# ViT tower on one Trainium2 core: the cast of the next image's rows moved between ACT's two kinds of square roots

## Chip, core and metric

One core of one Trainium2 chip runs the whole program. The metric is device time in microseconds (us) of one execution. Instructions are issued in order on each engine: PE (TensorE matmul; PEld is its weight load), DVE (VectorE), ACT (ScalarE), POOL (GpSimd), and SP (SyncE), which only issues DMAs here (SPq). Engines wait for each other by semaphores that the program writes out by hand.

## The reference, cut to what matters

64 images of 3 x 224 x 224 go through a patch embedding with a layer norm, an attention whose matrices are diagonal per channel, and a feed-forward layer whose hidden features are chosen per image:

```python
p = patches of 16 x 16 x 3                       # (64, 196, 768)
h = layernorm(p @ w_tok + b_tok) * gamma + beta  # (64, 196, 192)
z = layernorm(h)
q, k, v = z @ w_qkv                              # 12 heads of 16 channels
q, k = q / |q|, k / |k|                          # norms over the 196 tokens, per channel
attn = q * kT / (N + q * sum_k)                  # elementwise per channel and token
h = h + ((v * kT) * attn) @ w_attn + b_attn
z = layernorm(h)
mask = the 768 of 3072 features that a router picks from mean(z)
h = h + (relu(z @ w_mfc.T) * mask) @ w_ffn.T
```

## The kernel before, in words

The program has a first loop over the 64 images (embedding, first norm, attention, the pooled mean), a middle part that chooses the features, and a second loop over the images (the feed-forward layer). The change is in the first loop.

`over_images` writes each engine's loop out as steps n = 0, 1, 2, ...; in step n an engine works on several images at once, each at another stage: `on(k)` says that image n - k exists, and p = n % 2 chooses one of two buffers. The order inside a step is the order of issue on that engine.

One image passes through these pieces (line numbers are those of the profile):

- SP loads the image's rows from memory into `patches` (`load_x`, L405, six DMAs, shown as `arena`), once the image two before has been split by POOL; later it moves some planes inside SBUF (`move_planes`, L411, `work<-work`).
- ACT casts the rows to f16, the high half (`high_x`, L595, 128x1568). It waits for the load and for `embed_done` of the image two before.
- POOL subtracts that from the rows, which gives the low half (`low_x`, L504, 128x1568, both inputs in SBUF).
- PE multiplies both halves with the embedding weights in two halves of the image (L1206 to L1210); the second half ends with `embed_done`.
- DVE takes statistics (L793) and aggregates them (L804, `mv`); ACT takes the square roots of the variances (`sqrt_of_var`, L577 and L578, `sd`); DVE inverts them and makes the shifts (L813, L815, `ln`) and normalises (L824, `z`); POOL applies gamma and beta (`affine`, L494 and L497); ACT writes the second norm's rows (`normalise_h1`, L586, `hn`). Three norms of three different images share one L804, one pair of square roots and one L815 in a step; so L577 waits for the L804 of the step.
- PE transposes `hn` (L1218, L1220); ACT and DVE split it (L609, L898, L900); PE makes q, k, v (L1228 to L1234).
- ACT sums q and k and their squares (`attention_sums`, L629 to L641); POOL multiplies them (`sum_products`, L518 and L520); ACT takes the square roots (`attention_roots`, L649 and L651); POOL makes the denominators (`denominators`, L528 and L530); DVE inverts them (L847, `coef`) and makes the attention's output (`attention_result`, L852 to `yT_a` and L854 to `yT_b`: `vq` times `coef` times `k2`, all in SBUF).
- PE projects (`project`, L1265 and L1266); it waits for `yT` and for `keep_pooled` (L877, L878) of an earlier image. DVE adds the residual (`add_attention`, L865, `fresh`), which releases PE's pooled mean (L1277), which PE issues between the two halves of an embedding; DVE keeps the norm's factors (`keep_ln`, L872, a copy inside SBUF).
- In every second step a chunk of the feed-forward table is also made: PE L1286 and L1287, ACT L616 to L618 (`high_tab`), DVE three times L917 (`low_tab`, the first two with both inputs in SBUF).

POOL's step is, in this order:

```python
if on(0): low_x(n, p)
if on(3): affine(n - 3)
if on(8): copy_fresh(n - 8, p)
if on(6): sum_products(n - 6); denominators(n - 6)
```

and DVE's step begins with `attention_result` and `add_attention`, goes on with the statistics, L804, `attention_products` (L841, L842, `vq`), `low_hnT`, `keep_pooled`, `low_tab`, the inversion, L824, and ends with `keep_ln`.

Of the kernel before, what the change touches and what calls it, by code (L numbers as in the profile page):

```python
# [39 lines left out]
def vit_tower(nc, x, w_tok, b_tok, gamma, beta, w_qkv, w_attn, b_attn, w1, w2, w_mfc, w_ffn, out):  # L40
# [38 lines left out]
    with ctx:  # L79
# [253 lines left out]
        LAG1 = 8  # L333
        LAG2 = 4

        def over_images(eng, unroll, lag, body, after=None):

            for n in range(B + lag):
                body(n, n % unroll, n // unroll, lambda k, n=n: 0 <= n - k < B)
                if after and n in after:
                    after[n]()

        def at_least(eng, s, value):

            if not isinstance(value, int) or value > 0:  # L350
                eng.wait_ge(s, value)

        def by_pairs(p):

            return patches[p][0:KX, :, 0:JH].rearrange("p t (a k) -> p a t k", k=2)
# [215 lines left out]
        def _(act):  # L571
            def sqrt_of_var(c):

                act.wait_ge(ln_mv, c)

                at_least(act, ln_rs, c - 1)
                nc.scalar.activation(sd[0:HALF, 0, :], mv[0:HALF, 0, :, 1], ACT.Sqrt, bias=eps[0:HALF, 0:1])  # L577
                nc.scalar.activation(sd[0:HALF, 1:3, :], mv[0:HALF, 1:3, :, 1], ACT.Sqrt,  # L578
                                     bias=eps[0:HALF, 1:2]).then_inc(ln_sd, 1)

            def normalise_h1(m, c):
                act.wait_ge(ln_ready, c)

                at_least(act, hnT_done, m)
                for h in range(2):
                    last = nc.scalar.activation(hn[0:HALF, h, :], image(m)[:, h, :], ACT.Identity,  # L586
                                                scale=ln[0:HALF, 1, h, 0:1], bias=ln[0:HALF, 1, h, 1:2])
                last.then_inc(hn_ready, 1)

            def high_x(n, p):  # L590

                act.wait_ge(x_in[p], 32 * C_IN * (n // 2 + 1) if isinstance(n, int) else (n - p) * (16 * C_IN) + 32 * C_IN)

                at_least(act, embed_done, n - 1)
                nc.scalar.activation(x_h[0:KX, p, :, :, :], by_pairs(p), ACT.Copy).then_inc(x_h_ready, 1)  # L595
# [8 lines left out]
            def copy_hnT(m):  # L604
                act.wait_ge(hnT_done, m + 1)

                at_least(act, qkv_done, m)

                nc.scalar.activation(hnT_h[:, :, :].rearrange("p k t -> p (k t)"), ps[:, TRN, 0:2 * N], ACT.Copy,  # L609
                                     scale=S_HN).then_inc(hnT_h_ready, 1)  # L610

            def high_tab(c):
                act.wait_ge(tabT_done, c + 1)

                at_least(act, tab_out, 16 * c)
                nc.scalar.activation(tab_rows[:, 0:P], wm_in[:, 0:P], ACT.Copy, scale=S_MFC)  # L616
                nc.scalar.activation(tab_rows[:, 2 * P:2 * P + EB], wm_in[:, P:E], ACT.Copy, scale=S_MFC)
                nc.scalar.activation(tab_rows[:, 2 * E:3 * E], ps[0:CHUNK, TAB, 0:E], ACT.Copy,  # L618
                                     scale=S_FFN).then_inc(tab_h_ready, 1)

            def attention_sums(m, p):
                act.wait_ge(qkv_done, m + 1)

                at_least(act, vq_ready, m)
                at_least(act, sqsk_ready, m)
                at_least(act, roots_in_ready, m)
                at_least(act, roots_ready, m)
                at_least(act, y_ready, m - 1)
                nc.scalar.activation(q_s[:, 0, :], ps[:, QK_A, 0:N], ACT.Identity, accum_out=sums[:, 0, 0:1])  # L629
                nc.scalar.activation(q_s[0:EB, 1, :], ps[0:EB, QK_B, 0:N], ACT.Identity,  # L630
                                     accum_out=sums[0:EB, 0, 1:2])
                nc.scalar.activation(act_junk[:, 0, :], ps[:, QK_A, N:2 * N], ACT.Identity,
                                     accum_out=sums[:, 1, 0:1])

                nc.scalar.activation(act_junk[0:EB, 3, :], ps[EB:2 * EB, QK_B, 0:N], ACT.Identity,
                                     accum_out=sums[0:EB, 1, 1:2]).then_inc(sums_ready, 1)
                nc.scalar.activation(act_junk[:, 1, :], ps[:, QK_A, 0:N], ACT.Square, accum_out=squares[:, 0, 0:1])
                nc.scalar.activation(act_junk[0:EB, 2, :], ps[0:EB, QK_B, 0:N], ACT.Square,
                                     accum_out=squares[0:EB, 0, 1:2])
                nc.scalar.activation(k2[:, p, 0, :], ps[:, QK_A, N:2 * N], ACT.Square, accum_out=squares[:, 1, 0:1])  # L640
                nc.scalar.activation(k2[0:EB, p, 1, :], ps[EB:2 * EB, QK_B, 0:N], ACT.Square,  # L641
                                     accum_out=squares[0:EB, 1, 1:2]).then_inc(squares_ready, 1)

            def attention_roots(m):
                act.wait_ge(roots_in_ready, m + 1)
                act.wait_ge(squares_ready, m + 1)

                at_least(act, denom_ready, m)
                nc.scalar.activation(roots[:, 0, :], roots_in[:, :], ACT.Sqrt, scale=float(N * N))  # L649

                nc.scalar.activation(roots[:, 1, :], squares[:, 1, :], ACT.Sqrt,  # L651
                                     scale=(S_HN * S_QKV) ** 2).then_inc(roots_ready, 1)
# [24 lines left out]


            def step1(n, p, i, on):
                if on(0):  # L680
                    high_x(n, p)
                if on(5):
                    copy_hnT(n - 5)
                if on(6):
                    attention_sums(n - 6, p)
                if p == 1 and on(3):
                    high_tab(i - 1)
                if on(2) or on(8):
                    sqrt_of_var(n - 1)
                if on(4):  # L690
                    normalise_h1(n - 4, n - 1)
                if on(6):
                    attention_roots(n - 6)

            over_images(act, 2, LAG1 + 1, step1, after={1: high_wq, 2: copy_w2T})


            act.wait_ge(router_done, 1)
# [776 lines left out]
```

## Time and profile before

| what | value |
|---|---|
| median of 3 runs | 1283.19 us (1281.23 to 1283.23) |
| the profiled execution, its own time | 1280.94 us |
| its span in the profile | 1279.1 us |
| PE, PEld busy in the span | 1080.9 us (85%), 1008.6 us (79%) |
| DVE, ACT, POOL busy | 958.3, 781.5, 806.4 us (75%, 61%, 63%) |
| first loop, steady part | about 85 to 575 us |
| middle part | about 640 to 760 us |
| second loop | about 760 to 1279 us |

The profile is of one execution. Busy time is a union of an engine's instructions; a row of a timeline gives the start, the duration, the engine, the line, the operation, output and input, and in brackets the idle time of the engine just ahead of it with what ended it. Matmuls are pipelined, so their ends are modelled.

### The profile page before, as it was taken

The numbers are of one execution on the slowest core, as the hardware profiler recorded it, in microseconds if no ns is written. First come the engines' busy times: TensorE is split into PE (matmuls) and PEld (weight loads), VectorE is DVE, ScalarE is ACT, GpSimd is POOL, SyncE is SP. The second block draws the span as 40 slices with busy tenths as digits, with TensorE's granted clock in tenths as the row PEclk, the third lists the DMA queues.
The fourth block names the chain that finished last, engine by engine and source line by source line (L and its number), as shares of the span: only waits on it lengthen the run. The fifth ranks groups of instructions, "written<-read, shape, count | busy, mean of one in ns | idle before, by whom it ended". The sixth has DMA issues, their size and how long they took to land.

```text
span 1279.1 us, 35708 instructions
## 1 busy us (share of the span) xinstructions
PE 1080.9 (85%) x12640; PEld 1008.6 (79%) x12640; DVE 958.3 (75%) x3118; ACT 781.5 (61%) x2300; POOL 806.4 (63%) x953
## 2 busy tenths in 40 slices
PE   0689999999999999997731139999999999999998
PEld 0588888888888888886611139999999999899998
DVE  2457887777787778777468977877878778787784
ACT  2367777777777777775337415555555555555554
POOL 3457777777777777773100047777777777777773
PEclk9889999999999999998655559999999999999999
DMA  6786777777777677740000025555555555555553
GB/s 132 174 189 161 176 186 171 172 185 175 172 174 187 169 175 185 175 129 7 1 1 1 0 65 165 167 168 171 166 169 167 169 167 170 172 163 169 168 168 112
DMA packets 167749, 185.25 MB, mean 145 GB/s; under 512 B 30795, under 2 KB 149046, under 8 KB 167574
## 3 DMA queue, kind: packets, MB, share of 16 engines
q1 hardware_dynamic: 142998, 107.47, 34.9%
q0 software_dynamic: 24576, 75.52, 20.3%
q8 instruction: 101, 1.65, 0.6%
q14 instruction: 74, 0.61, 0.2%
HBM read 158.93 MB, written 14.35 MB: 135 GB/s over the span
## 4 chain that ended last, share of the span: by engine, by line
issue 26%; POOL 25%; PE 14%; DVE 13%; ACT 10%; DMA 6%; SPq 3%; DVEq 0%; ACTq 0%; POOLq 0%
POOL arena L560 24%; DMA arena<-ffn_table,index 5%; DVE stats L793 3%; PE ps L1265 2%; PE ps L1228 2%; PE ps L1266 2%; SPq L405 1%; ACT hn L586 1%; PE ps L1231 1%; DVE fresh L865 1%; DVE tab_rows L917 1%; PE ps L1229 1%; PE ps L1230 1%; PE ps L1233 1%; DVE mv L804 1%
## 5 line engine op out<-in xcount | busy, mean ns | idle before, releaser
L560 POOL DMA_INDIRECT arena<-ffn_table,index x384 | 395.8, 1031 | 228.2 <-issue 222.1
L504 POOL TENSOR_TENSOR work<-arena,work 128x1568 f16<-128x1568 f32 x64 | 203.6, 3181 | 98.1 <-ACT work L595 98.1
L749 ACT ACTIVATE work<-ps 128x392 f16<-128x392 f32 x192 | 95.5, 497 | 191.7 <-PE ps L1234 151.1
L1428 PE MATMUL ps<-arena,work 128*98 128x192 f16 x768 | 189.4, 247 | 10.7 <-DVE work L1149 9.1
L1208 PE MATMUL ps<-wtok_h,work 128*98 128x192 f16 x768 | 192.6, 251 | 0.0
L1210 PE MATMUL ps<-wtok_h,work 128*98 128x192 f16 x768 | 192.6, 251 | 0.0
L1209 PE MATMUL ps<-wtok_l,work 128*98 128x192 f16 x768 | 192.6, 251 | 0.0
L1430 PE MATMUL ps<-arena,work 128*98 128x192 f16 x768 | 188.9, 246 | 0.0
L1429 PE MATMUL ps<-arena,work 128*98 128x192 f16 x768 | 188.9, 246 | 0.0
L741 ACT ACTIVATE work<-ps 128x768 f16<-128x768 f16 x192 | 148.7, 809 | 28.1 <-PE ps L1401 25.8
L1127 DVE TENSOR_TENSOR index<-groups_f,ps 32x6 uint32<-32x6 f32 x256 | 38.8, 151 | 101.4 <-DMA arena<-ffn_table,index 98.5
L595 ACT ACTIVATE work<-arena 128x1568 f16<-128x1568 f32 x64 | 98.0, 1531 | 24.3 <-DMA arena<-in_x_dram 17.3
L586 ACT ACTIVATE hn<-resid,ln 98x192 f32<-98x192 f32 x128 | 63.1, 539 | 81.1 <-DVE ln L815 81.1
L1428 PEld LDWEIGHTS ps<-arena,work 128*98 128x98 f16 x768 | 95.1, 124 | 16.8 <-issue 15.7
L1149 DVE SCALAR_TENSOR_TENSOR work<-ps,work 128x392 f16<-128x392 f32 x192 | 98.5, 561 | 9.2 <-ACT work L749 6.8
L1208 PEld LDWEIGHTS ps<-wtok_h,work 128*98 128x98 f16 x768 | 98.6, 128 | 0.0
L1209 PEld LDWEIGHTS ps<-wtok_l,work 128*98 128x98 f16 x768 | 98.3, 128 | 0.0
L1210 PEld LDWEIGHTS ps<-wtok_h,work 128*98 128x98 f16 x768 | 98.3, 128 | 0.0
L1265 PE MATMUL ps<-wp_a,yT_a 128*98 128x192 f32 x256 | 68.3, 350 | 34.8 <-DVE pooled_b L878 34.8
L1231 PE MATMUL ps<-hnT_h,work 128*128 128x196 f16 x384 | 95.9, 250 | 0.0
L1228 PE MATMUL ps<-hnT_h,work 128*128 128x196 f16 x384 | 95.5, 249 | 0.0
L1230 PE MATMUL ps<-hnT_h,work 128*128 128x196 f16 x384 | 95.3, 248 | 0.0
(229 smaller groups left out, 3607.4 us busy)
## 6 DMA issues: line engine op xcount, KB each, us to landing
arena<-in_x_dram SPq DMA_DIRECT2D x384, 196.0 KB, 3.9
work<-work SPq DMA_DIRECT2D x192, 49.0 KB, 2.0
out_dram<-fresh SPq DMA_DIRECT2D x64, 147.0 KB
arena<-ffn_table,index POOLq DMA_INDIRECT x384
ffn_table<-tab_rows SPq DMA_DIRECT2D x32, 144.0 KB, 4.2
wm_in<-in_L_ffn_w_mfc_dram SPq DMA_DIRECT2D x32, 72.0 KB, 3.4
wf_a<-in_L_ffn_w_proj_dram SPq DMA_DIRECT2D x32, 48.0 KB, 3.2
wf_b<-in_L_ffn_w_proj_dram SPq DMA_DIRECT2D x32, 24.0 KB, 3.1
```

The lines of the kernel that those rows point to most:

```text
L504: pool.tensor_tensor(x_l[0:KX, p, :, :, :], by_pairs(p), x_h[0:KX, p, :, :, :], ALU.subtract).then_inc(x_l_ready, 1)
L560: pool.indirect_dma_start(gathered[g][:, s, :], None, table, bass.IndirectOffsetOnAxis(index[g % 2][:, s:s + 1], 0)).then_inc(rows_in[g], 16)
L741: nc.scalar.activation(wT[:, s, :, :, :].rearrange("p a k f -> p (a k f)"), ps[:, WT[s % 2], :].bitcast(F16)[:, 0:6 * P], ACT.Copy).then_i ...
L1208: nc.tensor.matmul(o, x_h[:, p, j // 2, half, j % 2], wtok_h[:, j, :], start=False, stop=False)
L1209: nc.tensor.matmul(o, x_h[:, p, j // 2, half, j % 2], wtok_l[:, j, :], start=False, stop=False)
L1210: last = nc.tensor.matmul(o, x_l[:, p, j // 2, half, j % 2], wtok_h[:, j, :], start=False, stop=(j == JM - 1))
L1228: nc.tensor.matmul(o, w_high, hnT_h[:, 0, :], start=True, stop=False)
L1230: nc.tensor.matmul(o, w_low, hnT_h[:, 0, :], start=False, stop=False)
L1231: nc.tensor.matmul(o, w_last, hnT_h[:, 1, :], start=False, stop=False)
L1428: nc.tensor.matmul(o, hid_h[:, s, half], w_high, start=(s == 0), stop=False)
L1429: nc.tensor.matmul(o, hid_h[:, s, half], w_low, start=False, stop=False)
L1430: last = nc.tensor.matmul(o, hid_l[:, s, half], w_high, start=False, stop=(s == SLOTS - 1))
```

## The change

In ACT's first loop the cast `high_x` of the next image (n + 1, the other buffer) is issued after the square roots of the variances and before the attention's roots; the attention's roots are issued before `normalise_h1` instead of after it. The first image is cast ahead of the loop, and the two pieces of set-up that were hung on steps 1 and 2 hang on steps 0 and 1. Nothing is added or removed, and no other engine's program is touched.

```diff
             def step1(n, p, i, on):
-                if on(0):
-                    high_x(n, p)
                 if on(5):
                     copy_hnT(n - 5)
                 if on(6):
...
                     high_tab(i - 1)
                 if on(2) or on(8):
                     sqrt_of_var(n - 1)
+                if on(-1):
+                    high_x(n + 1, 1 - p)
+                if on(6):
+                    attention_roots(n - 6)
                 if on(4):
                     normalise_h1(n - 4, n - 1)
-                if on(6):
-                    attention_roots(n - 6)
-
-            over_images(act, 2, LAG1 + 1, step1, after={1: high_wq, 2: copy_w2T})
+
+            high_x(0, 0)
+            over_images(act, 2, LAG1 + 1, step1, after={0: high_wq, 1: copy_w2T})
```

## Rows read from the trace of the kernel before

**Rows 1.** Busy time by engine, first loop's steady part; clock, DMA share, GB/s last.

```profile
82.00:575.00 493.00, 473.03 (x4793) 436.92 (x4792) 388.15 (x1616) 377.00 (x1455) 358.95 (x455) 1.00 0.72 173
```

**Rows 2.** Waits from 100 to 500 us: total us, times, longest us.

```profile
PE ps L1265 <- DVE pooled_b L878: 17.0, 24, 1.5
```

**Rows 3.** Timeline of ACT from 313.9 us, a step with the table's chunk.

```profile
313.90 0.28 ACT L577 ACTIVATE sd<-mv,eps 98x2 f32<-98x2 f32 x1
314.09 0.29 ACT L578 ACTIVATE sd<-mv,eps 98x4 f32<-98x4 f32 x1
...
316.22 0.19 ACT L649 ACTIVATE roots<-roots_in 128x2 f32<-128x2 f32 x1
...
316.41 1.53 ACT L595 ACTIVATE work<-arena 128x1568 f16<-128x1568 f32 x1
```

**Rows 4.** Timeline of POOL at 300.8 us.

```profile
300.82 3.19 POOL L504 TENSOR_TENSOR work<-arena,work 128x1568 f16<-128x1568 f32 x1 [0.98 <-ACT work L595]
```

**Rows 5.** Timeline of DVE from 317.3 us.

```profile
317.28 0.42 DVE L852 SCALAR_TENSOR_TENSOR yT_a<-vq,coef,k 128x196 f32<-128x196 f32 x1
...
317.95 0.54 DVE L865 TENSOR_TENSOR fresh<-ps,resid 98x384 f32<-98x384 f32 x1
...
320.48 0.51 DVE L804 BATCH_NORM_AGGREGATE mv<-stats 98x2 f32<-98x6 f32 x6 [0.17 <-DVE stats L793]
...
322.24 0.14 DVE L878 COPY pooled_b<-ps 64x1 f32<-64x1 f32 x1
```

**Rows 6.** Timeline of POOL from 575 us, after the last `low_x`.

```profile
575.07 0.20 POOL L530 TENSOR_TENSOR denom<-denom,roots 128x2 f32<-128x2 f32 x1
575.22 1.00 POOL L494 TENSOR_TENSOR z<-z,gam 98x384 f32<-98x384 f32 x1
576.29 1.02 POOL L497 TENSOR_TENSOR resid<-z,bet 98x384 f32<-98x384 f32 x1
```

**Rows 7.** Timeline of DVE in the same stretch.

```profile
575.50 0.93 DVE L852 SCALAR_TENSOR_TENSOR yT_a<-vq,coef,k 128x196 f32<-128x196 f32 x1
576.36 1.17 DVE L854 SCALAR_TENSOR_TENSOR yT_b<-vq,coef,k 64x196 f32<-64x196 f32 x1
577.45 0.54 DVE L865 TENSOR_TENSOR fresh<-ps,resid 98x384 f32<-98x384 f32 x1
```

**Rows 8.** All L530: duration in ns (least, median, most), first and last start.

```profile
L530 POOL TENSOR_TENSOR denom<-denom,roots x64: 194/195/197, 81.8 to 630.1; 128x2 f32<-128x2 f32 x64
```

**Rows 9.** Timeline of POOL near the loop's start, each right behind another POOL instruction.

```profile
54.55 1.04 POOL L494 TENSOR_TENSOR z<-z,gam 98x384 f32<-98x384 f32 x1
...
56.63 3.12 POOL L504 TENSOR_TENSOR work<-arena,work 128x1568 f16<-128x1568 f32 x1
```

**Rows 10.** Timeline of DVE near the loop's start, and from 590.7 us.

```profile
51.95 3.73 DVE L917 SCALAR_TENSOR_TENSOR tab_rows<-wm_in,tab_rows 96x128 f16<-96x128 f32 x2 [1.03 <-ACT tab_rows L618]
...
56.08 3.69 DVE L815 SCALAR_TENSOR_TENSOR ln<-mv,ln 98x6 f32<-98x6 f32 x1
...
590.73 0.42 DVE L917 SCALAR_TENSOR_TENSOR tab_rows<-wm_in,tab_rows 96x128 f16<-96x128 f32 x2 [0.20 <-ACT tab_rows L618]
...
592.42 0.16 DVE L872 COPY ffn_ln<-ln 98x4 f32<-98x4 f32 x1
```

**Rows 11.** Timeline of PE from 302 us, and at 590.7 us.

```profile
302.07 0.85 PE L1277 MATMUL ps<-ffn_ln,fresh 98*128 98x1 f32 x8
...
304.38 0.25 PE L1210 MATMUL ps<-wtok_h,work 128*98 128x192 f16 x1
...
590.67 0.58 PE L1265 MATMUL ps<-wp_a,yT_a 128*98 128x192 f32 x1 [2.98 <-DVE pooled_b L878]
```

**Rows 12.** Busy time by engine right after that wait; columns as in rows 1.

```profile
590.00:594.00 4.00, 3.33 (x13) 2.88 (x14) 2.76 (x13) 2.23 (x10) 1.11 (x4) 0.59 0.16 43
```

**Rows 13.** Timeline of SP's DMA issues from 306.3 us.

```profile
306.28 4.79 SPq L405 DMA_DIRECT2D arena<-in_x_dram  x6
```

**Rows 14.** DMA issues by line: count, size of each, median us to landing.

```profile
arena<-in_x_dram SPq DMA_DIRECT2D x384, 196.0 KB, 3.9
```

## The prediction

> **What bounds the kernel now.** I read the busy times by stage first: in the steady part of the first loop PE is busy 473 of 493 us at full clock, 2.4 GHz [rows 1], so the most that any reordering can win there is some 20 us of 1281. The waits say where those 20 us are: PE stands still ahead of the projection L1265, in every second step, 24 times and 17.0 us between 100 and 500 us [rows 2]. It waits for DVE, and the chain that ended last shows why: DVE's step starts when POOL's denominators (L530) are ready, those wait for ACT's roots, and the roots stand behind `normalise_h1`, which waits for DVE's inversion. So the loop is a ring through DVE, PE, ACT and POOL. Its pace: from the first L530 to that of image 57, 82.0 to 575.3 us, 57 images take 493.3 us, 8.65 us each [rows 6, 8].
>
> The reader should see two more things. ACT has free time between its square roots of variances (over at 314.38) and the attention's roots (316.22) [rows 3], part of which is a wait for `ln`; this the change fills. And `low_x` on POOL stands idle 0.98 us until the cast L595 is done [rows 4]; today this delay comes after every L530, and DVE's L852 and L854 run within it.
>
> **What the change moves.** Nothing is added; all costs are of order. I call the end of L530 of one image D and count from it.
>
> What it gives, if nothing else stirs. In a step with the table's chunk, L578 starts 0.19 after L577 [rows 3], so the cast can start at 314.28. It takes 1.53 us and overlaps the next instruction by some 0.09 (as L577 of 0.28 does: 0.19 to its neighbour [rows 3]), 1.44 in all: roots at 315.72 instead of 316.22. That is 0.50 us for two images.
>
> What it costs. With the cast ahead of the roots, the next image's `low_x` is already released when POOL finishes L530. POOL then goes straight on to it. Where something behind L530 was ready, that is at the loop's end, where no `low_x` is left, it started 0.05 us before L530's end (575.22 against 575.27) [rows 6]. There DVE's L852 started at 575.50, into the running L494, and took 0.93 us, ending 0.21 after it; normally it takes 0.42 [rows 5, 7]. L854 started into L497 and ended 0.22 after that (577.53 against 577.31) [rows 6, 7]. Near the loop's start L815, a tiny instruction, started at 56.08 and ended at 59.77, as `low_x` ended (59.75) [rows 9, 10]. So a DVE instruction with two inputs in SBUF stands still while a POOL instruction that reads SBUF runs. After the change every L852 meets a `low_x` of 3.19 us [rows 4] that began 0.28 us earlier. It is the price that I take; the present trace hides it because POOL is waiting for the cast.
>
> Step by step after D = 0: `low_x` from -0.05 to 3.13. L852 wants 0.23, ends 0.21 after it, 3.34. L494 comes back to back (-0.05) and takes 1.04 where a DVE instruction got in ahead of it [rows 9]: 3.08 to 4.12. That one gets in there is what the two L917 show, which with 3.73 us from 51.95 end 55.68, 0.09 after L494's end: the second alone waited for L494 [rows 9, 10]. L854 then ends 0.22 after L494, 4.34, and L865 starts 0.08 ahead of that [rows 7]: 4.26. Now it is L852 + 0.67 [rows 5], D + 0.90. So DVE is 3.36 us late in each image.
>
> From there the ring closes over ACT. L804 ends 3.04 after L865 starts (320.99 - 317.95) [rows 5]: 7.30. Its signal to ACT 0.05 (an estimate, near the 0.07 from L494's end to the start of L497, which waits for it [rows 6]), the two square roots 0.38 [rows 3]: 7.73. The cast 1.44: roots at 9.17. From the roots' start to L530's end is 0.83 today (316.22 to L852 less 0.23, 317.05) [rows 3, 5]: 10.00. The step is 10.00 us where it was 8.65. It has a collision for images 0 to 56 (image 57's next `low_x` would be that of image 64): 57 x 1.35 = +77 us.
>
> What else moves, costed at nothing. *The cast's other waits.* `embed_done` of the image two before: L865 ends at 4.80, PE's L1277 waits for it, from there to the end of the embedding is 2.56 [rows 11], so about 7.5, just ahead of 7.73; without this cover every us on PE would be one on the step. The rows from memory: a load's issues now end 7.06 us after the `low_x` before it (311.07 against 304.01) and land 3.9 later [rows 4, 13, 14], some 11 in all; the next cast of that buffer comes 14.6 later (10.00 + 7.73 - 3.13). SP's moves and table DMAs only start earlier against their users. *`normalise_h1`* goes behind the roots; PE has the projection and q, k, v ahead of its transposes, and without these the price is at most the 1.84 us between 314.38 and 316.22. *PE* is no bound: 8.3 us an image [rows 1] of 10.0. *The set-up*: ACT's copies come ahead of the first square roots instead of behind them; at three images I take nothing, bounds 3 us either way (a third of a step). *The last images* have no cast and stay.
>
> Sum: 1280.94 (the profiled execution, 2.3 under the median and near the lowest) + 77 = **1358 us**.
>
> The bounds of the hold, which the trace shows in other shapes only. Low: L854 slips in with L852, then L865 starts at 3.59, the step is 9.33, +39: 1320. High: POOL doesn't let DVE in between; L815, waiting since 56.08, was passed by the `low_x` that began at 56.63 right behind another POOL instruction [rows 9, 10]. Then L852 waits for L494, L854 for L497, L865 starts at 5.35, the step is 11.09, +139: 1420. I take the middle, since the boundary behind a `low_x` is that of the L917.
>
> **Rivals.**
>
> *Faster: DVE isn't held.* The ring is then shorter by 0.50 us for two images; PE's wait of 17.0/24 = 0.71 us would allow that [rows 2]. 57 images: -14, 1267 us. It decides if the hold costs L852 and L854 together under some 0.25 us an image; for it speaks only that L852 to L854 show no hold in the loop now, against it rows 7. Chance 0.06; that the two cancel, 0.02.
>
> *The copy L872 is held too.* It is the last of DVE's step. L878 starts 4.29 after L865 [rows 5], at 8.55, L917 after some 0.06, L872 1.69 later [rows 10]: 10.30 in the steps with the table's chunk, while the next `low_x` starts at 9.95. If held, it gets the place at `low_x`'s end, L852 falls behind L494 and L854 behind L497: L865 1.09 later in 28 images, +31, 1389 us. No row shows this copy under a long POOL instruction. The Trainium skill, "SBUF — State Buffer", section "Who interferes with whom", says that copies can run in a mode that uses both of DVE's ports and then contend with GpSimd as two-input instructions do, whoever starts first keeping the ports for its whole length; by that rule L872 stands still here, and the time is that of this rival. The rows neither confirm nor refute it. Chance 0.20.
>
> *The clock falls.* PE's gap ahead of the projection becomes about 1.2 us in each image (7.5 to L878's end, 8.69). Gaps of up to 1.5 left the clock at full speed [rows 1, 2]; one of 2.98 was followed by 0.59 of it, mostly the 1.2 GHz level [rows 11, 12]. If PE ran at the lower level through the pooled mean and the half embedding, these 2.56 us [rows 11] would double, `embed_done` would come at 10.0 and the step be 12.3; in a part of the images that gives 1380 to 1440. Chance 0.09.
>
> *The hold at its low or high bound*: 1320, chance 0.07; 1420, chance 0.06.
>
> **How the numbers follow.** The step of 10.00 us has the rest, 0.50, and gives 1358. Left out of the range are the cases with no hold (0.08), the low bound (0.07) and the upper half of the falling clock (0.04): 1330 to 1421. About 0.2%, 2.6 us, is what a measurement of this kernel can tell from no change. Faster 0.06, same 0.02, slower 0.92.
>
> **What would show it.** Right: L852 at about 3.1 us and L854 at about 1.1 in nearly every image, `low_x` starting within 0.1 of L530's end, 10.0 us from L530 to L530, PE about 80% busy there. L852 still at 0.42 would overturn the forecast; a step of 11 in every second image, with L872 at 3 us, would be the copy; a granted clock under 1.00 between 100 and 600 us the third rival. Wrong I could also be through `embed_done`, which comes only 0.2 us ahead of the cast.

## The result and the profile after

The changed kernel takes 1423.38 us (median of four runs, 1415.18 to 1424.73) against 1283.13 us for the kernel before on the same chip: 1.108 times as long, interval [1.104, 1.113]. The forecast was 1358 us in a range of 1330 to 1421. The direction and the main mechanism, `low_x` holding DVE's attention output, came as forecast. A second hold and the falls of TensorE's clock behind it were not in the sum, and the time lies 2 us outside the range.

The profiled execution took 1424.73 us with a span of 1422.9. From the first L530's end to that of image 57, 57 steps now take 630.8 us, 83.86 to 714.7, instead of 493.2: 137.6 of the 143.8 us by which the span grew. The loop's start has 1.8 and the rest of the program 4.4. So everything is to be explained in the steady part of the first loop.

In the new file the lines of DVE and PE stand one higher: yT_a is L853, yT_b L855, the residual L866, the copy L873, the pooled mean L1278, the projection L1266, `pooled_b` L879, the last embedding matmul L1211. Lines of ACT and POOL have kept their numbers.

Of the page, the busy times and the row of granted clock by slices; the first loop is the first half of the slices, and the 8s among its 9s show that the clock was not full all through:

```profile
PE 1144.6 (80%) x12640; PEld 1056.4 (74%) x12640; DVE 1136.2 (80%) x3118; ACT 784.4 (55%) x2300; POOL 809.5 (57%) x953
...
PEclk9789989899999998989886555799999999999999
```

DVE has 178 us more of busy time with the same instructions. Busy time that grows without new work is time in which instructions stand still while they count as running. The steady part by engine, columns as in [rows 1], and after it the waits from 100 to 500 us, as in [rows 2]:

```profile
84.00:714.00 630.00, 530.93 (x4759) 478.58 (x4757) 564.72 (x1605) 378.06 (x1453) 361.08 (x453) 0.91 0.57 135
```

```profile
PE ps L1278 <- DVE fresh L866: 32.6, 26, 2.1
PE ps L1266 <- DVE pooled_b L879: 31.4, 25, 1.6
```

The granted clock is 0.91 instead of 1.00. PE waits at two places where it had one: ahead of the projection, as before, and new ahead of the pooled mean, which needs DVE's residual.

**A step as it was forecast.** ACT, then POOL, then DVE of one step (answers to [rows 3 to 5]):

```profile
313.80 0.29 ACT L578 ACTIVATE sd<-mv,eps 98x4 f32<-98x4 f32 x1
313.99 1.53 ACT L595 ACTIVATE work<-arena 128x1568 f16<-128x1568 f32 x1
315.41 0.20 ACT L649 ACTIVATE roots<-roots_in 128x2 f32<-128x2 f32 x1
...
316.06 0.20 POOL L530 TENSOR_TENSOR denom<-denom,roots 128x2 f32<-128x2 f32 x1
316.21 3.17 POOL L504 TENSOR_TENSOR work<-arena,work 128x1568 f16<-128x1568 f32 x1
319.34 1.12 POOL L494 TENSOR_TENSOR z<-z,gam 98x384 f32<-98x384 f32 x1
320.53 1.01 POOL L497 TENSOR_TENSOR resid<-z,bet 98x384 f32<-98x384 f32 x1
...
316.29 0.17 DVE L848 RECIPROCAL coef<-denom 128x2 f32<-128x2 f32 x1 [0.69 <-POOL denom L530]
316.49 3.11 DVE L853 SCALAR_TENSOR_TENSOR yT_a<-vq,coef,k 128x196 f32<-128x196 f32 x1
319.52 1.15 DVE L855 SCALAR_TENSOR_TENSOR yT_b<-vq,coef,k 64x196 f32<-64x196 f32 x1
320.60 0.54 DVE L866 TENSOR_TENSOR fresh<-ps,resid 98x384 f32<-98x384 f32 x1
```

The reader should see that `low_x` starts 0.05 us before L530 ends, that yT_a of 0.42 us now takes 3.11 and ends with `low_x`, and that yT_b then ends with L494. The residual starts 4.34 us after L530's end (forecast 4.26). Where the clock stays full, steps of this kind measure 10.04 to 10.09 us, three of them 10.3 to 10.4; the forecast was 10.00. (The step shown is longer, 12.04, as the clock falls at 321.3.) The reciprocal L848, which reads one tensor in SBUF, starts under the same `low_x` and isn't held: 0.17 us.

**A step as it was not forecast.** POOL and DVE 86 us later, in a step with the table's chunk, where DVE's step is longer:

```profile
401.92 0.20 POOL L530 TENSOR_TENSOR denom<-denom,roots 128x2 f32<-128x2 f32 x1
402.07 3.17 POOL L504 TENSOR_TENSOR work<-arena,work 128x1568 f16<-128x1568 f32 x1
405.19 1.00 POOL L494 TENSOR_TENSOR z<-z,gam 98x384 f32<-98x384 f32 x1
406.27 1.02 POOL L497 TENSOR_TENSOR resid<-z,bet 98x384 f32<-98x384 f32 x1
...
402.42 2.84 DVE L873 COPY ffn_ln<-ln 98x4 f32<-98x4 f32 x1
405.36 1.05 DVE L853 SCALAR_TENSOR_TENSOR yT_a<-vq,coef,k 128x196 f32<-128x196 f32 x1
406.34 1.17 DVE L855 SCALAR_TENSOR_TENSOR yT_b<-vq,coef,k 64x196 f32<-64x196 f32 x1
407.43 0.54 DVE L866 TENSOR_TENSOR fresh<-ps,resid 98x384 f32<-98x384 f32 x1
```

Here the copy of the norm's factors, 4 numbers a partition and 0.16 us of work, comes to DVE after `low_x` has begun and stands still for 2.84 us. It takes the place at `low_x`'s end that yT_a had, so yT_a waits out L494 and yT_b L497. The residual starts 5.36 us after L530's end, 1.02 later than in the other step. Such a step is 11.01 to 11.03 us where the clock stays full (one is 11.24); the one shown ends in a fall of the clock and takes 11.44. By the table of instructions (least, median, most in ns), the copy is normally short; 20 of the 57 images have it long. The other eight steps with a chunk are the loop's first and seven right behind a step that a fall of the clock had lengthened.

```profile
L873 DVE COPY ffn_ln<-ln x64: 156/160/2873, 103.5 to 783.2; 98x4 f32<-98x4 f32 x64
```

**And what follows it.** PE across the same step, the two gaps in brackets, and the busy times by engine around them (columns as in [rows 1]):

```profile
400.97 0.54 PE L1266 MATMUL ps<-wp_a,yT_a 128*98 128x192 f32 x2 [1.29 <-DVE pooled_b L879]
...
408.12 0.90 PE L1278 MATMUL ps<-ffn_ln,fresh 98*128 98x1 f32 x8 [1.39 <-DVE fresh L866]
```

```profile
406.00:410.00 4.00, 2.61 (x30) 2.41 (x29) 3.68 (x10) 2.51 (x15) 2.02 (x5) 1.00 0.43 123
410.00:417.00 7.00, 6.18 (x31) 4.96 (x30) 6.32 (x20) 3.07 (x7) 3.84 (x4) 0.51 0.57 125
417.00:423.00 6.00, 6.00 (x68) 5.66 (x67) 4.97 (x20) 4.00 (x21) 2.58 (x5) 1.00 0.46 117
```

After the second gap the granted clock is at about half, the 1.2 GHz level, and then full again. All 20 images with a held copy have the two gaps, 1.28 to 1.64 and 1.35 to 1.41 us, some 7 us apart. A fall follows 12 of them; in the other 8, with gaps of the same sizes, the clock stays full. Seven more falls come two steps behind one of these, at a gap of 2.1 to 2.3 us ahead of the pooled mean. Where such a fall lies over the half embedding, its end comes too late for the next cast, and the cast waits on the ring itself, which it does in no undisturbed step:

```profile
326.02 1.53 ACT L595 ACTIVATE work<-arena 128x1568 f16<-128x1568 f32 x1 [1.87 <-PE ps L1211]
```

Between 100 and 600 us the cast waits so 13 times, 15.0 us in all. Behind the loop's start, steps touched by a fall measure 11.2 to 12.5 us. Between the first L530 and image 57's, 118 us pass at the lower level.

**The account.** 57 steps of 10.06 us would be 573.4; the 20 held copies add 20 x 0.97 = 19.4; 38.0 of the measured 630.8 remain. The steps that a fall of the clock touches are 38.3 us longer by this count; outside them the last of the 57 steps, which has no cast in it, is 1.4 us shorter, and four steps of 0.2 to 0.35 us more nearly make that up. So, from the forecast: 1358 + 3.4 (10.06 for 10.00) + 19.4 (copy) + 38.0 (clock) + 6.2 (start and the rest of the program) = 1425, the profiled execution's 1424.7.

### The profile page after: what moved, and what is told of

Read it like the earlier page. It is cut to its first block, busy times and chain, and to the rows that moved or that the text cites. A ratio compares the mean times of both kernels' runs of the same rounds, so it can differ in the third digit from the quotient of the medians.

```text
span 1422.9 us, 35708 instructions
## 1 busy us (share of the span) xinstructions
PE 1144.6 (80%) x12640; PEld 1056.4 (74%) x12640; DVE 1136.2 (80%) x3118; ACT 784.4 (55%) x2300; POOL 809.5 (57%) x953
## 4 chain that ended last, share of the span: by engine, by line
POOL 30%; issue 25%; DVE 19%; PE 13%; DMA 5%; ACT 5%; SPq 2%; DVEq 0%; ACTq 0%; POOLq 0%
POOL arena L560 21%; POOL work L504 5%; DMA arena<-ffn_table,index 5%; DVE ffn_ln L873 4%; DVE stats L794 4%; DVE yT_b L855 2%; POOL z L494 2%; POOL resid L497 2%; PE ps L1266 1%; DVE mv L805 1%; PE ps L1278 1%; PE ps L1267 1%; ACT work L595 1%; PE ps L1211 1%; PE ps L1209 1%
## 5 line engine op out<-in xcount | busy, mean ns | idle before, releaser
L1211 PE MATMUL ps<-wtok_h,work 128*98 128x192 f16 x768 | 203.3, 265 | 0.0
L1210 PE MATMUL ps<-wtok_l,work 128*98 128x192 f16 x768 | 203.2, 265 | 0.0
L1209 PE MATMUL ps<-wtok_h,work 128*98 128x192 f16 x768 | 202.9, 264 | 0.0
L853 DVE SCALAR_TENSOR_TENSOR yT_a<-vq,coef,k 128x196 f32<-128x196 f32 x64 | 141.1, 2205 | 2.2
L528 POOL TENSOR_TENSOR denom<-roots,sqsk 128x2 f32<-128x2 f32 x64 | 12.6, 196 | 212.8 <-ACT roots L651 212.8
L609 ACT ACTIVATE hnT_h<-ps 128x392 f16<-128x392 f32 x64 | 31.8, 497 | 175.1 <-PE ps L1221 175.1
L1266 PE MATMUL ps<-wp_a,yT_a 128*98 128x192 f32 x256 | 80.2, 401 | 59.5 <-DVE pooled_b L879 58.5
L1278 PEld LDWEIGHTS ps<-ffn_ln,fresh 98*128 98x128 f32 (+1 forms) x512 | 59.1, 180 | 65.2 <-issue 63.3
L1278 PE MATMUL ps<-ffn_ln,fresh 98*128 98x1 f32 (+1 forms) x512 | 63.0, 236 | 54.9 <-DVE fresh L866 54.1
L1211 PEld LDWEIGHTS ps<-wtok_h,work 128*98 128x98 f16 x768 | 105.3, 137 | 0.0
L1210 PEld LDWEIGHTS ps<-wtok_l,work 128*98 128x98 f16 x768 | 105.1, 137 | 0.0
```

What stands on the lines that cost most here:

```text
L853: nc.vector.scalar_tensor_tensor(out=yT_a[:, p, :], in0=vq[:, p, 0, :], scalar=coef[:, 0:1], in1=k2[:, p, 0, :], op0=ALU.mult, op1=ALU.mult)
L1209: nc.tensor.matmul(o, x_h[:, p, j // 2, half, j % 2], wtok_h[:, j, :], start=False, stop=False)
L1210: nc.tensor.matmul(o, x_h[:, p, j // 2, half, j % 2], wtok_l[:, j, :], start=False, stop=False)
L1211: last = nc.tensor.matmul(o, x_l[:, p, j // 2, half, j % 2], wtok_h[:, j, :], start=False, stop=(j == JM - 1))
L1278: last = nc.tensor.matmul(o, fresh[0:HALF, p, h, chans], ffn_ln[0:HALF, bass.ds(m, 1), h, 0], start=(h == 0), stop=(h == 1))
```

## The experiments

The theory after the result: `low_x` right behind L530 holds DVE's attention output (some 77 us); in steps with the table's chunk it holds the copy too (20 us); the copy's hold opens PE's second gap, and in some of the steps with two gaps the clock falls (38 us). Its rivals: that the copy's hold has the clock as its cause and not the other way round, that the falls come from the one gap ahead of the projection that all steps have, and that it isn't the overlap with `low_x` that costs, but the new order on ACT itself. Four kernels (the overlap taken away, the copy moved, the fill with the copy moved, the four pieces) ran beside the kernel before at 1282.97 us (median of 13 runs), the other four beside it at 1282.57 (of 7).

**The overlap taken away.** POOL's `low_x` waits also for the attention's output of the step, so DVE has it behind it when `low_x` starts:

```diff
             def low_x(n, p):
                 pool.wait_ge(x_h_ready, n + 1)
+                at_least(pool, y_ready, n - 6)
```

> The changed order on ACT is kept; POOL's low_x of an image waits for one more semaphore, y_ready, so it starts only when L853 and L855 (yT_a, yT_b) of the step before it are done, as it did by chance before the change. Theory (the loss is the hold of yT by low_x, and what follows from it): L853 and L855 back at 0.42 and 0.41 us in nearly every image, the clock at full speed through the first loop, the ring shorter than before by the 0.5 us per two images that the order gives: 8.3 to 8.45 us an image, 1262 to 1272 us. Rival (the order itself costs, through later normalised rows or a cast that waits): the time stays over 1400 us. Third (hold and gain cancel): 1283.

Measured: 1278.15 us (1274.2 to 1280.98), 0.9958 [0.9942, 0.9973]. L530 and `low_x` in the trace:

```profile
305.20 0.20 POOL L531 TENSOR_TENSOR denom<-denom,roots 128x2 f32<-128x2 f32 x1
306.51 3.18 POOL L505 TENSOR_TENSOR work<-arena,work 128x1568 f16<-128x1568 f32 x1 [1.12 <-issue]
```

yT_a and yT_b are back at 0.42 and 0.41 us, the granted clock from 83 to 569 us at 1.00, and the whole loss is gone (145 us less than the changed kernel), with the new order on ACT kept. So the cost is the overlap and what hangs on it, not the order of ACT's work as such. The time is above what was expected: the step is 8.53 us. A wait that was costed at nothing is in the trace, of the cast for the rows from memory. It comes 18 times between 100 and 500 us:

```profile
ACT work L596 <- DMA arena<-in_x_dram: 12.5, 18, 2.0
```

The likely reading is that `low_x` is later in the step, so the load behind it is too, while the cast is earlier: a load that had slack no longer has it. How much of the difference this wait makes was not measured by itself.

**The copy taken out of the way.** `keep_ln` is issued ahead of the normalisation of the embedding, so it is over when `low_x` starts; all else is as in the changed kernel:

```diff
+                if on(7):
+                    keep_ln(n - 7, n)
                 if on(1):
                     normalise_embedded(n - 1, 1 - p, n)
-                if on(7):
-                    keep_ln(n - 7, n)
```

> The changed kernel, with DVE's copy L873 (keep_ln) issued ahead of L825 (normalise_embedded) instead of behind it, so that it is over before low_x starts. Theory (20 of the 57 steps are longer by 1 us since this copy is held by low_x like an instruction with two inputs in SBUF): no copy over 1 us, L853 held for 3.1 us in all of the 57 images instead of 37, no steps of 11.0 us, those left are 10.05 and the ones in which the clock fell: 20 us less at least, 1385 to 1403 us, the more the fewer falls. Rival (the long steps all come from the clock): 1420 us as before, with the same falls.

Measured: 1363.54 us (1360.65 to 1364.44), 1.062 [1.059, 1.065], less than was expected, and within 6 us of the forecast's 1358. The copy, yT_a and the window without the loop's first steps:

```profile
L873 DVE COPY ffn_ln<-ln x64: 169/170/172, 99.1 to 722.5; 98x4 f32<-98x4 f32 x64
```

```profile
110.00:655.00 545.00, 463.72 (x4535) 416.85 (x4534) 517.04 (x1532) 356.67 (x1379) 345.67 (x432) 1.00 0.61 147
...
403.57 0.17 DVE L873 COPY ffn_ln<-ln 98x4 f32<-98x4 f32 x1
404.74 3.12 DVE L853 SCALAR_TENSOR_TENSOR yT_a<-vq,coef,k 128x196 f32<-128x196 f32 x1
```

yT_a is held in all 57 images (median 2.87 us), the copy in none, and the step is 10.10 us. The granted clock is 1.00 over the window although PE waits ahead of the projection more often than in the changed kernel:

```profile
PE ps L1266 <- DVE pooled_b L879: 49.6, 39, 1.6
```

PE's gap ahead of the pooled mean is small here (12.7 us in 28 waits from 110 to 655 us), 0.41 in the place of the 1.39 above:

```profile
413.78 0.54 PE L1266 MATMUL ps<-wp_a,yT_a 128*98 128x192 f32 x2 [1.64 <-DVE pooled_b L879]
419.96 0.90 PE L1278 MATMUL ps<-ffn_ln,fresh 98*128 98x1 f32 x8 [0.41 <-DVE fresh L866]
```

So here the gap ahead of the projection, with a small one beside it, doesn't bring the clock down, and in the changed kernel the copy's hold comes first and the clock after it. That the clock would keep falling here was the miss in what was expected.

**The gaps filled, copy out of the way.** The kernel above, and PE does 15 matmuls whose results nobody reads, at the two places where it waits:

```diff
+                if on(0) and on(8):
+                    for _ in range(3):
+                        nc.tensor.matmul(ps[0:HALF, EMB[p], E:2 * E], bias_rows[:, :], btok[:, :],
+                                         start=True, stop=True)
                 if on(8):
                     pool_tokens(n - 8, p)
                 if on(0):
                     embed(n, p, 1)
+                if on(0) and on(6):
+                    pe.wait_ge(vq_ready, n - 4)
+                    pe.wait_ge(squares_ready, n - 4)
+                    for _ in range(12):
+                        nc.tensor.matmul(ps[0:HALF, V_AB, 0:E], bias_rows[:, :], btok[:, :],
+                                         start=True, stop=True)
                 if on(6):
                     project(n - 6, p)
```

> As e2_keep_first, and PE gets idle matmuls where it waited: 3 ahead of the pooled mean and 12 ahead of the projection, 98x192 each, into PSUM columns that are written again before they are read. The result doesn't change; the matmuls keep PE busy. Theory (the rest of the loss over the forecast is the clock, which falls because of PE's gaps): granted clock 1.00 from 110 to 640 us, all steps at 10.0 to 10.1 us, 1350 to 1368 us, the forecast's 1358. Rival (the falls follow from something else, or cost nothing): the time of e2_keep_first or more, since 15 matmuls are added.

Measured: 1366.24 us (1364.29 to 1372.01), 1.065 [1.061, 1.069]. There was no fall left to win back, and by itself the fill costs about 3 us. That makes it a fair probe for the next run.

**The gaps filled, copy where it was.** The changed kernel and the same 15 matmuls:

> The changed kernel with its copy L873 where it was, and PE's 15 idle matmuls of e3_keep_fill in the steps. It parts the copy's own hold from the clock's falls. Theory (the copy's hold is worth 1.0 us in each second step, and the rest of the long steps is the clock, which falls in PE's gaps): granted clock 1.00 from 110 to 640 us, the copy held in 25 to 28 images, steps alternating 10.06 and 11.03, 57 x 10.55 = 601 us in place of 631: 1390 to 1400 us. Rival (the falls cost nothing of their own): 1415 us or more. Other rival (the clock alone, the copy costs nothing): 1363 us.

Measured: 1394.28 us (1390.83 to 1396.38), 1.086 [1.084, 1.088], as expected. The window and the copy:

```profile
110.00:685.00 575.00, 533.97 (x5392) 490.98 (x5391) 540.40 (x1547) 361.75 (x1401) 343.55 (x435) 0.99 0.58 141
```

```profile
L873 DVE COPY ffn_ln<-ln x64: 157/160/3106, 102.5 to 754.9; 98x4 f32<-98x4 f32 x64
```

The copy is held in 21 images, the steps are 10.06 and 11.03 us, and in the window the clock falls at five places only, shortly. Only PE's program differs from the changed kernel's: 29 us come back. The copy's hold stays and costs by itself what the account says: 57 x 10.06 + 21 x 0.97 = 593.8 of this kernel's 602.6 us; the rest lies in the first steps and around the five falls. The kernel with the same fill and the copy out of the way takes 28 us less (1366.24): the 20 us of the held copies and what is left of the falls.

**`low_x` in four pieces.** The changed kernel, with four instructions of 128x392 for the one of 128x1568:

```diff
-                pool.tensor_tensor(x_l[0:KX, p, :, :, :], by_pairs(p), x_h[0:KX, p, :, :, :],
-                                   ALU.subtract).then_inc(x_l_ready, 1)
+                for a in range(0, JH // 2, 1):
+                    part = slice(a, a + 1)
+                    last = pool.tensor_tensor(x_l[0:KX, p, part, :, :], by_pairs(p)[:, part], x_h[0:KX, p, part, :, :],
+                                              ALU.subtract)
+                last.then_inc(x_l_ready, 1)
```

> The changed kernel, with low_x issued as four instructions of 128x392 instead of one of 128x1568, back to back. Theory (the hold lasts as long as the one POOL instruction, and DVE gets in at its end): a piece takes some 0.86 us; L853 ends at about 1.0 us after L530's end, L855 at about 1.9, so 2.4 us earlier than in the changed kernel; a step of about 9.3 us, no or few falls of the clock, 1300 to 1330 us. Rival (POOL keeps the port over instructions that follow back to back): as the changed kernel, 1423 us.

Measured: 1296.49 us (1294.37 to 1298.82), 1.011 [1.008, 1.014], a little under the range.

```profile
302.55 0.19 POOL L533 TENSOR_TENSOR denom<-denom,roots 128x2 f32<-128x2 f32 x1
302.70 3.85 POOL L506 TENSOR_TENSOR work<-arena,work 128x392 f16<-128x392 f32 x4
302.98 0.87 DVE L856 SCALAR_TENSOR_TENSOR yT_a<-vq,coef,k 128x196 f32<-128x196 f32 x1
303.77 1.09 DVE L858 SCALAR_TENSOR_TENSOR yT_b<-vq,coef,k 64x196 f32<-64x196 f32 x1
```

The overlap is as complete as in the changed kernel, the work is the same, and the four pieces take 0.68 us more than the one. Yet yT_a waits 0.87 us in place of 3.11 and yT_b 1.09: each waits for the end of the piece that runs, and 127 us of the 140 come back. What costs is the length of the one instruction that runs at the other engine, not the amount of its work.

**Each half of the change alone.** First the cast early, the attention's roots behind `normalise_h1` as before:

```diff
                 if on(-1):
                     high_x(n + 1, 1 - p)
-                if on(6):
-                    attention_roots(n - 6)
                 if on(4):
                     normalise_h1(n - 4, n - 1)
+                if on(6):
+                    attention_roots(n - 6)
```

> One part of the change alone: the cast of the next image stands between the two kinds of roots, but the attention's roots stay behind normalise_h1, as before. Theory (the early release of low_x is what costs): yT_a held for 3 us in 57 images, the ring longer than in the changed kernel by normalise_h1 and its wait for ln, 10.9 to 11.4 us a step, the copy over before low_x starts and so not held: 1415 to 1470 us, by how often the clock falls. Rival (it is the later normalised rows that cost): near 1283 us.

Measured: 1446.09 us (1442.95 to 1448.52), 1.127 [1.125, 1.130], as expected.

```profile
L853 DVE SCALAR_TENSOR_TENSOR yT_a<-vq,coef,k x64: 421/3110/3315, 80.5 to 794.8; 128x196 f32<-128x196 f32 x64
```

The early cast alone makes the whole hold. With the roots later, L530 and `low_x` come after the copy, which is never held; but the ring is longer (steps of 10.92 and 11.43 us without a fall), and 117 us pass at half clock. PE's waits from 100 to 500 us are again two large ones:

```profile
PE ps L1278 <- DVE fresh L866: 42.8, 28, 2.3
PE ps L1266 <- DVE pooled_b L879: 32.6, 30, 1.6
```

So a held copy is one way to come to two such gaps, and to the falls, and not the only one.

Then the roots ahead of `normalise_h1` in the kernel before, the cast where it was:

```diff
+                if on(6):
+                    attention_roots(n - 6)
                 if on(4):
                     normalise_h1(n - 4, n - 1)
-                if on(6):
-                    attention_roots(n - 6)
```

> The other part alone: the kernel before with attention_roots ahead of normalise_h1, the cast at the start of the next step as before. Theory: low_x is released by the cast, which now ends after normalise_h1, some 2.5 us behind the roots, so yT_a and yT_b run at 0.42 and 0.41; but low_x, affine, copy_fresh, sum_products (5.97 us on POOL), roots, normalise_h1 and cast make a ring of 8.7 us: 1283 to 1290 us. Rival (the later normalised rows cost): over 1300 us.

Measured: 1292.59 us (1290.76 to 1295.17), 1.008 [1.007, 1.010], a little over the range.

```profile
L852 DVE SCALAR_TENSOR_TENSOR yT_a<-vq,coef,k x64: 421/423/1119, 83.5 to 642.5; 128x196 f32<-128x196 f32 x64
```

```profile
POOL work L504 <- ACT work L595: 86.5, 45, 2.5
ACT roots L649 <- POOL roots_in L520: 84.0, 44, 2.5
```

No hold in these 57 images, and no gain: ACT reaches the roots before POOL has made their input and stands there, with the cast queued behind it; POOL in turn waits for the cast, both in about every step (400 us / 8.85 = 45). That is the ring which was expected at 8.7 us a step. It measures 8.85, where the kernel before has 8.65, and 57 x 0.20 = 11 us is the loss of 10; what in the ring takes the 0.15 us more wasn't followed.

**Roots, then cast, then `normalise_h1`, with `low_x` behind the attention's output.** The one order that the runs so far leave as a gain:

```diff
-                if on(-1):
-                    high_x(n + 1, 1 - p)
                 if on(6):
                     attention_roots(n - 6)
+                if on(-1):
+                    high_x(n + 1, 1 - p)
                 if on(4):
                     normalise_h1(n - 4, n - 1)
...
                 pool.wait_ge(x_h_ready, n + 1)
+                at_least(pool, y_ready, n - 6)
```

> A version that may beat both: on ACT the attention's roots first, then the cast of the next image, then normalise_h1; on POOL low_x waits for y_ready as in e1_lowx_after_y. Theory: no hold, denominators earlier by the cast's 1.44 us in half of the steps, PE nearly the bound: 8.3 to 8.45 us a step, 1262 to 1276 us. Rival (the loads of the rows set the pace, as ACT's waits for them in e1_lowx_after_y hint): 1276 to 1283 us.

Measured: 1264.59 us (1261.81 to 1267.79), 0.987 [0.985, 0.989], 1.3% less than the kernel before. The steady part:

```profile
81.00:555.00 474.00, 468.25 (x4771) 433.76 (x4770) 370.67 (x1613) 375.90 (x1455) 359.26 (x455) 1.00 0.75 180
```

PE is busy 468 of 474 us at full clock. The step is 8.32 us, and yT_a 0.42: the 20 us that the first view of the kernel before put as the most that any order could win are nearly all there (18 us). The cast's wait for the rows, 21 times and 14.5 us from 83 to 569 us in the first experiment, is down to a single one of 0.5 us.

## Why the prediction was wrong

**What held.** `low_x` starts 0.05 us before L530's end; yT_a takes 3.11 us (forecast about 3.1), yT_b 1.15 (about 1.1); DVE gets in at `low_x`'s end, as the choice between the two bounds had it; the ring closes over the statistics and ACT. The step so made is 10.06 us against 10.00, and the kernel in which nothing else happens takes 1363.5 us against 1358. The overlap and what hangs on it are shown as the cause by the run that takes it away and by the one that shortens `low_x`'s instructions. PE's share was put at about 80%; undisturbed it is 463.72 of 545, 85%.

**The step that failed is that the copy at DVE's end isn't held.** The sum took the copy L872 at nothing. Among the rivals the prediction worked its hold out, place and mechanism, with the residual 1.09 us later (measured 1.02), and gave it 0.20, since no row showed this copy under a long POOL instruction. The lack of a row is no evidence against. The rows near it pointed both ways: L815 of [rows 10], two inputs and as tiny, took 3.69 us, while in the kernel before the statistics of a single tensor in SBUF run in 0.34 to 0.36 us, 112 of these 128 inside a `low_x`:

```profile
L793 DVE BATCH_NORM_STATS2 stats<-fresh x128: 341/352/364, 95.1 to 637.9; 98x6 f32<-98x192 f32 x128
```

So the number of inputs alone didn't settle it; the copy was held, and the statistics and the reciprocal L848 were not. The Trainium skill, "SBUF — State Buffer", section "Who interferes with whom", states that copies can contend with GpSimd as two-input instructions do, and that whoever starts first keeps the ports for the length of its instruction. The traces agree: the copy took 2.84 us where it alone takes 0.16. That rule should have been the case, and the bare row's silence the rival.

**The second part of the same step: rivals priced as if only one could happen.** This part is the larger one. The held copy was priced at +31 us with a full clock (20 of 57 images in place of 28; 19 us by the account), the falling clock by itself with its gap ahead of the projection. But the copy's hold makes DVE's residual late, PE's pooled mean waits for the residual, and this second gap was in no step of the prediction. The two gaps in one step are 1.29 and 1.39 us; each alone is of a size that [rows 1, 2] show at full clock, and the kernel with the copy out of the way keeps it with 1.3 to 1.6 us ahead of the projection and 0.41 ahead of the pooled mean. Twelve of the twenty images with both are followed by a fall, and the falls cost more (38 us) than the held copies that open the second gap (19 us). Filling PE's gaps gives back 29 us.

**`embed_done`**, named as the thin cover, gave way just so: never in an undisturbed step, 13 times where the clock had fallen.

**Left open.** What decides which step the clock falls in isn't settled: in the changed kernel 8 of the 20 images with both gaps kept it full. Nor are two gaps needed. In the kernel with the fill and the copy where it was, a gap ahead of the pooled mean is left, 28.1 us in 27 waits from 110 to 685 us; the clock fell after five of them, 1.13 to 1.39 us long and each ten steps (105.8 us) after the last, and not after others of 1.12 to 1.33. Whether the gaps' sum, their place in the step or something else decides was not tried.

## What to carry to other kernels

Moving an instruction earlier on one engine releases what waits for it on another: ask which short instructions of DVE will then lie under a long one of POOL, copies in SBUF among them, and count the whole queue's shift for each. When a rival makes an engine late, price the other rivals again with that lateness in place, the clock above all; consequences add up and don't exclude each other. The early start can be kept if the long instruction is made to wait for the short ones (1264.59 us) or is cut into pieces (1296.49 us).

## What the runs showed of the hardware

A copy of 98x4 numbers, one input, stood still for 2.84 us under a POOL instruction that reads SBUF, as one with two inputs does. Other instructions with one input in SBUF weren't held: the reciprocal L848 took 0.17 us under `low_x`, the statistics L793 0.34 to 0.36 under it in the kernel before. Where POOL's instructions come back to back, one DVE instruction got in at the end of each and the next one waited for the next boundary: yT_a at `low_x`'s end, yT_b at L494's, or all one place later with the copy first. Not every time: L815 of [rows 9, 10] was passed over at one boundary. And the granted clock fell to half behind 12 of 20 steps with two gaps of 1.3 to 1.6 us on a PE that was otherwise busy, and in another kernel behind five steps with one gap of 1.13 to 1.39 us, the other gap filled. With the copy out of the way, gaps of 1.3 to 1.6 us ahead of the projection and a smaller one, mostly 0.4, ahead of the pooled mean kept it full from 114 to 655 us.
